# A graph and expert network on one core: residual and last bias moved out of TensorE in the second gather, and one product per block for the edges' places

## What was changed

In the second gather the two products that put b2b and the residual x into `psO` are gone. VectorE adds `psO` to the block of x instead, and the statistics and the normalization read x from SBUF; ScalarE's copy of `psO` into x (`keep`) is gone too. b2b is added to x, a block per turn, by VectorE in the first gather.

In the edge stage the two selector products per block are replaced by two more rows (the high and low part of the counts) below the 125 rows of the marks, brought there by two DMAs, with 256 and 1 in the matching rows of `rank`. ScalarE no longer builds the selectors `sel`. The load of x and what follows in its queue now waits until the destination keys have landed.

```diff
@@ edges
+        rank, rankf, lane = sb("rank", [P, P], BF16), sb("rankf", [P, P], F32), sb("lane", [P, 3], F32)
-        sel = sb("sel", [NB, 2, NB, P], BF16)
...
+            s.wait_ge(d_in, 16)
             s.dma_start(c.x[:, 0:NB - 1, :], x[0:(NB - 1) * P, :].rearrange("(b p) d -> p b d", p=P)).then_inc(x_in, 16)
...
+            s.wait_ge(split_done, 1)
+            for q in range(2):
+                s.dma_start(hot1[PP + q:PP + q + 1, :, :], split[:, q, :]).then_inc(moved, 16)
             s.wait_ge(recs, 1)
...
-            v.scalar_tensor_tensor(rank[:, :], c.ident[:, :], -FAR, c.tri[:, :], ALU.mult, ALU.add).then_inc(made, 1)
+            v.scalar_tensor_tensor(rankf[:, :], c.ident[:, :], -FAR, c.tri[:, :], ALU.mult, ALU.add)
+            v.tensor_scalar(lane[:, 0:1], c.part[:, :], float(PP), None, ALU.is_lt)
+            v.tensor_scalar(lane[:, 1:2], c.part[:, :], float(PP), 256.0, ALU.is_equal, ALU.mult)
+            after(v.tensor_scalar(lane[:, 2:3], c.part[:, :], float(PP + 1), None, ALU.is_equal))
+            after(v.tensor_tensor(lane[:, 1:2], lane[:, 1:2], lane[:, 2:3], ALU.add))
+            v.tensor_scalar(rank[:, :], rankf[:, :], lane[:, 0:1], lane[:, 1:2], ALU.mult, ALU.add).then_inc(made, 1)
...
             t.wait_ge(split_done, 1)
-            t.wait_ge(made, 3)
+            t.wait_ge(made, 1)
+            t.wait_ge(moved, 32)
             def place(b):
                 if b >= 2:
                     t.wait_ge(nearer, b - 1)
                 w = psR[:, b % 2, 0:EP]
-                t.matmul(w, rank[0:PP, :], hot(1, b), start=True, stop=False)
-                for q in range(2):
-                    ins = t.matmul(w, sel[:, q, b, :], split[:, q, :], start=False, stop=(q == 1))
-                ins.then_inc(ranked, 1)
+                t.matmul(w, rank[0:PP + 2, :], hot1[0:PP + 2, b, :], start=True, stop=True).then_inc(ranked, 1)
...
-            a.activation(sel[:, 0, :, :], eye, ACT.Copy, scale=256.0).then_inc(made, 1)
-            a.copy(sel[:, 1, :, :], eye).then_inc(made, 1)
@@ gather_gin1
+                s.dma_start(bo[:, :], b2b.partition_broadcast(P)).then_inc(eps_in, 16)
...
-            gather_sums(v, m, regs, late=late)
+            def biased(i):
+                x = flat(c.x[:, bass.ds(i - 2, 1), :])
+                v.tensor_tensor(x, x, bo[:, :], ALU.add)
+            gather_sums(v, m, regs, biased, late)
@@ gather_gin2, TensorE
+            t.sem_inc(kept, 1)
...
                 if z == 0:
-                    t.load([reg], c.order[0][0:1, bass.ds(i, 1)])
-                    blk = t.snap(reg, min_val=0, max_val=NB - 1)
-                    t.wait_ge(normed, i - 1)
-                    t.matmul(psO[:, 0:D], c.ones[0:1, :], bo[:, :], start=True, stop=False)
-                    t.matmul(psO[:, 0:D], c.ident[:, :], flat(c.x[:, bass.ds(blk, 1), :]), start=False, stop=False)
+                    t.wait_ge(kept, i - 1)
                     t.wait_ge(act, i)
                 for k in (2 * z, 2 * z + 1):
-                    ins = t.matmul(psO[:, 0:D], hT[:, k * P:(k + 1) * P], w[:, k, :], start=False, stop=(k == HC - 1))
+                    ins = t.matmul(psO[:, 0:D], hT[:, k * P:(k + 1) * P], w[:, k, :], start=(k == 0), stop=(k == HC - 1))
@@ gather_gin2, ScalarE
-            def keep(i):
-                a.load([ahead], c.order[0][0:1, bass.ds(i, 1)])
-                blk = a.snap(ahead, min_val=0, max_val=NB - 1)
-                a.wait_ge(st_done, i - 1)
-                a.copy(flat(c.x[:, bass.ds(blk, 1), :]), psO[:, 0:D]).then_inc(kept, 1)
...
             def norm(i):
+                a.load([ahead], c.order[0][0:1, bass.ds(i, 1)])
+                blk = a.snap(ahead, min_val=0, max_val=NB - 1)
...
-                a.activation(pay[:, :], psO[:, 0:D], ACT.Identity, bias=shift[:, 0:1], scale=rs[:, 0:1]).then_inc(normed, 1)
+                a.activation(pay[:, :], flat(c.x[:, bass.ds(blk, 1), :]), ACT.Identity, bias=shift[:, 0:1], scale=rs[:, 0:1]).then_inc(normed, 1)
@@ gather_gin2, VectorE
             def after(i):
+                v.load([own], c.order[0][0:1, bass.ds(i, 1)])
+                x = flat(c.x[:, bass.ds(v.snap(own, min_val=0, max_val=NB - 1), 1), :])
                 v.wait_ge(down, i - 1)
-                v.bn_stats(st[:, :], psO[:, 0:D]).then_inc(st_done, 1)
+                v.tensor_tensor(x, psO[:, 0:D], x, ALU.add).then_inc(kept, 1)
+                v.wait_ge(kept, i)
+                tick(v, m.ticks)
+                v.bn_stats(st[:, :], x).then_inc(st_done, 1)
```

More of the change, by code:

```diff
@@ L159, in edges @@
         pick = sb("pick", [P, 2 * NB - 1], BF16)
-        rank = sb("rank", [P, P], BF16)
-        sel = sb("sel", [NB, 2, NB, P], BF16)
+        rank, rankf, lane = sb("rank", [P, P], BF16), sb("rankf", [P, P], F32), sb("lane", [P, 3], F32)
+        assert PP + 2 <= P
         seen, offs = sb("seen", [NB, EP], F32), sb("offs", [NB, EP], F32)
@@ L183, in edges @@
                  "totals", "meta_done", "cols", "past_done", "spread", "ranked", "nearer", "tallied", "begun", "capped", "fell", "befores",
-                 "step", "recs", "copied", "stored", "st_done", "mv_done", "sd_done", "shifted", "scanned", "next_in")
+                 "step", "recs", "copied", "stored", "st_done", "mv_done", "sd_done", "shifted", "moved", "scanned", "next_in")
         (filled, d_in, s_in, w_in, x_in, iota_done, marked, counted, made, split_done, numbered, totals, meta_done, cols,
          past_done, spread, ranked, nearer, tallied, begun, capped, fell, befores, step, recs, copied, stored, st_done, mv_done, sd_done,
-         shifted, scanned, next_in) = (sem(n) for n in names)
+         shifted, moved, scanned, next_in) = (sem(n) for n in names)
         block = cx.enter_context(nc.Block())
@@ L422, in _ @@
             a.dma_start(wt[0:PP, :], weight.rearrange("(p t) -> p t", t=EP)).then_inc(w_in, 16)
-            eye = c.ident[0:NB, 0:NB].rearrange("p (b o) -> p b o", o=1).to_broadcast([NB, NB, P])
-            a.activation(sel[:, 0, :, :], eye, ACT.Copy, scale=256.0).then_inc(made, 1)
-            a.copy(sel[:, 1, :, :], eye).then_inc(made, 1)
             a.wait_ge(s_in, 16)
@@ L1525, in turns_of, with gather_gin1 @@
             turn(i)
-def gather_gin1(nc, sh, c, table, table2, w1a, b1a, w1b, b1b, w2a, eps2):
+def gather_gin1(nc, sh, c, table, table2, w1a, b1a, w1b, b1b, w2a, eps2, b2b):
     D, NB, H = sh.D, sh.NB, sh.HG
@@ L1540, in gather_gin1 @@
         ba, bb = sb("ba", [P, HC], F32), sb("bb", [P, HC], F32)
-        scale = sb("scale", [P, 2], F32)
+        scale, bo = sb("scale", [P, 2], F32), sb("bo", [P, D], F32)
         xin = sb("xin", [P, D], F32)
@@ L1674, in late @@
             def late():
-                v.wait_ge(eps_in, 16)
+                v.wait_ge(eps_in, 32)
                 v.tensor_scalar(scale[:, 1:2], scale[:, 0:1], 1.0, None, ALU.add).then_inc(scaled, 1)
-            gather_sums(v, m, regs, late=late)
+            def biased(i):
+                x = flat(c.x[:, bass.ds(i - 2, 1), :])
+                v.tensor_tensor(x, x, bo[:, :], ALU.add)
+            gather_sums(v, m, regs, biased, late)
 def gather_sums(v, m, regs, after=None, late=None, finish=None):
@@ L1712, in gather_sums, with gather_gin2 @@
             after(i)
-            finish(i)
-def gather_gin2(nc, sh, c, dram, table, b2a, w2b, b2b, wg, bg, ew1):
+            if finish:
+                finish(i)
+def gather_gin2(nc, sh, c, dram, table, b2a, w2b, wg, bg, ew1):
     D, NB, H, X = sh.D, sh.NB, sh.HG, sh.X
@@ L1728, in gather_gin2 @@
         hin, hT = free[:, HC * D:HC * D + H], free[:, HC * D + H:HC * D + 2 * H]
-        bh, bo = sb("bh", [P, HC], F32), sb("bo", [1, D], F32)
+        bh = sb("bh", [P, HC], F32)
         wgt, bgt = sb("wg", [P, KC, X], F32), sb("bg", [1, X], F32)
@@ L1744, in _ @@
                 s.dma_start(bh[:, :], b2a.rearrange("(h p) -> p h", p=P)).then_inc(w_in, 16)
-                s.dma_start(bo[:, :], b2b.rearrange("(o n) -> o n", o=1)).then_inc(w_in, 16)
                 s.dma_start(wgt[:, :, :], wg.rearrange("(k p) n -> p k n", p=P)).then_inc(w_in, 16)
@@ L1769, in _ @@
         def _(t):
-            reg = t.alloc_register("pe_g2")
             t.sem_inc(act, 1)
+            t.sem_inc(kept, 1)
             t.sem_inc(normed, 1)
@@ L1776, in rows_in @@
                 if isinstance(i, int) and i == 2:
-                    t.wait_ge(w_in, 80)
+                    t.wait_ge(w_in, 64)
                 t.wait_ge(picked, i - 1)
@@ L1838, in _ @@
             ahead, own = a.alloc_register("ac_g2a"), a.alloc_register("ac_g2b")
-            a.wait_ge(w_in, 80)
-            def keep(i):
-                a.load([ahead], c.order[0][0:1, bass.ds(i, 1)])
-                blk = a.snap(ahead, min_val=0, max_val=NB - 1)
-                a.wait_ge(st_done, i - 1)
-                a.copy(flat(c.x[:, bass.ds(blk, 1), :]), psO[:, 0:D]).then_inc(kept, 1)
+            a.wait_ge(w_in, 64)
             def root(i):
@@ L1873, in network @@
                 if not (isinstance(i, int) and i == 2):
```

(16 more changed lines are left out.)

## What the kernel has to compute

```python
x = x + gnn0(layernorm(x), src, dst, edge_weight)     # weighted neighbour sums, two 256x256 products
x = x + ffn0(layernorm(x))                            # experts, 256 -> 512 -> 256
x = x + gin(layernorm(x), src, dst)
x = x + ffn1(layernorm(x))                            # top 2 of 8 experts, 256 -> 1024 -> 256

def gin(x, src, dst):
    h = (1 + eps1) * x + segment_sum(x[src], dst)     # first gather, rows of 256
    h = relu(relu(h @ W1a + b1a) @ W1b + b1b)         # 256 -> 512 -> 512
    h = (1 + eps2) * h + segment_sum(h[src], dst)     # second gather
    return relu(h @ W2a + b2a) @ W2b + b2b            # the product with W2a is made before the sum: rows of 512
```

## The kernel as it stood

| | |
|---|---|
| time, median of 3 | 2650.96 us (2649.03 to 2652.55) |
| the profiled execution | 2650.22 us |
| its span in the trace | 2648.4 us |
| PE busy | 2269.8 us (86%) |
| POOL busy | 1483.4 us (56%) |
| DVE busy | 1196.5 us (45%) |
| ACT busy | 1144.0 us (43%) |
| mean granted TensorE clock | 0.889 |

### Its profile

How to read it: one execution, slowest core, us unless ns; L and a number is a source line. 1 busy time by engine, 2 the same in 40 slices (tenths; PEclk the granted TensorE clock), 3 DMA queues, 4 the chain that set the end, 5 groups by cost and what they waited for, 6 DMA issues and landing times. The chain is left out here.

```text
span 2648.4 us, 52630 instructions
## 1 busy us (share of the span) xinstructions
PE 2269.8 (86%) x10505; PEld 1563.9 (59%) x10506; DVE 1196.5 (45%) x3505; ACT 1144.0 (43%) x3213; POOL 1483.4 (56%) x1557
## 2 busy tenths in 40 slices
PE   6777778774998799698998986989999976999998
PEld 2344444433886688366666663444444435999997
DVE  7444444442665233444444443555666645222222
ACT  5365555554776356122222213444545533333332
POOL 0377777775333211677777774776777743444443
PEclk7677776766999899699999998999999997999999
DMA  2133333335995100433333345776777766221221
GB/s 70 36 105 103 103 102 99 100 100 177 301 296 177 40 17 25 134 117 120 117 117 121 117 112 131 235 250 230 222 216 218 216 151 188 35 34 33 37 35 23
DMA packets 221467, 335.03 MB, mean 127 GB/s; under 512 B 100785, under 2 KB 131077, under 8 KB 221274
## 3 DMA queue, kind: packets, MB, share of 16 engines
q0 software_dynamic: 83968, 228.83, 29.6%
q1 hardware_dynamic: 137174, 105.07, 13.1%
q10 hardware_dynamic: 260, 0.40, 0.1%
HBM read 258.97 MB, written 79.45 MB: 128 GB/s over the span
## 5 line engine op out<-in xcount | busy, mean ns | idle before, releaser
L1462 POOL DMA_INDIRECT g_grows<-table,g_idx x832 | 786.7, 946 | 332.4 <-issue 201.0
L1474 PE MATMUL g_psA<-g_grows,g_hot 128*128 128x256 f32 (+1 forms) x1664 | 674.7, 520 | 115.8 <-DMA g_grows<-table,g_idx 83.0
L785 POOL DMA_INDIRECT spread_rows<-pay,placei x416 | 404.7, 973 | 198.8 <-ACT pay L721 108.6
L1474 PEld LDWEIGHTS g_psA<-g_grows,g_hot 128*128 128x128 f32 x1664 | 291.2, 197 | 379.5 <-issue 165.9
L1517 DVE TENSOR_TENSOR e<-g_psA,e 128x512 f32 x416 | 287.6, 691 | 202.5 <-PE g_psA L1474 148.6
L1517 DVE TENSOR_TENSOR xn<-g_psA,xn 128x256 f32 x416 | 175.9, 423 | 256.9 <-PE g_psA L1474 230.5
L656 PE MATMUL psG<-e,hotT 128*128 x1248 | 260.2, 351 | 15.8 <-ACT pay L721 5.2
L612 DVE TENSOR_SCALAR hot<-row,base,rec_w 128x128 bf16<-128x128 f32 x416 | 151.1, 364 | 216.8 <-DMA spread_rows<-pay,placei 195.8
L2284 POOL DMA_INDIRECT out_dram<-e_y,token_to x56 | 118.0, 2107 | 228.6 <-DVE e_y L2255 221.2
L2224 ACT ACTIVATE e_hT<-e_psH,eb 128x128 f32<-128x128 f32 x448 | 127.6, 368 | 256.9 <-PE e_psH L2172 256.8
L721 ACT ACTIVATE pay<-psG,rec_w 128x256 f32<-128x256 f32 x416 | 194.3, 474 | 96.7 <-PE psG L656 73.3
(11 more groups left out here) (340 smaller groups left out, 3031.4 us busy)
## 6 DMA issues: line engine op xcount, KB each, us to landing
r_rows<-spread_rows SPq DMA_DIRECT2D x225, 257.0 KB, 3.3
e<-in_L_ffn_W_dram SPq DMA_DIRECT2D x16, 1024.0 KB
g_grows<-table,g_idx POOLq DMA_INDIRECT x832, 3.5
rec_w<-records SPq DMA_DIRECT2D x416, 2.0 KB
spread_rows<-pay,placei POOLq DMA_INDIRECT x416
table<-g_out SPq DMA_DIRECT2D x25, 256.0 KB
tokens<-g_pay SPq DMA_DIRECT2D x25, 128.0 KB
x<-in_x_dram SPq DMA_DIRECT2D x1, 3072.0 KB
```

Source lines behind the costliest of these rows:

```text
L785: g.indirect_dma_start(dram.spread, bass.IndirectOffsetOnAxis(ap=place[:, j:j + 1], axis=0), pay[:, j, :], None, bounds_check=sh.E - 1, oo ...
L1462: g.indirect_dma_start(m.rows[:, j, :], None, m.table, bass.IndirectOffsetOnAxis(ap=m.idx[:, j:j + 1], axis=0)).then_inc(m.row_in[j], 16)
L1474: t.matmul(m.psA[:, j % m.B, 0:m.F], m.hot[:, j, :], m.rows[:, j, :], start=True, stop=True).then_inc(m.summed, 1)
```

## Measured

New time over old: 0.9939, so faster.

The kernel after the change takes 2633.86 us (median of 4, 2632.26 to 2636.6) against 2649.99 us before (median of 4 beside it): ratio 0.9939, interval 0.9927 to 0.9951, 16.1 us less. The forecast was 2635 us. The profiled executions took 2650.2 us before and 2636.6 us after.

A forecast was written before the change was run, and what follows sets the result against it. VectorE's waits for keys and TensorE bound the edge stage; GpSimd's fetches would set the second gather's turn. Edge stage minus 8.5 us, second gather minus 8, first gather plus 1: minus 15.5 us, to 2635 us, between 2622 and 2647.

The forecast's parts named there:

- One product per block in the edge stage: Edge stage: one product per block hides behind VectorE; about ten of 25 blocks are paced by TensorE, 5.5 us off.
- The copies of the counts: Edge stage: the two copies of the split counts hide behind other VectorE work, costing at most 1 us.
- Keys earlier: Edge stage start: holding x back brings the destination keys from 10.24 to about 6.5 us; 3.5 us off.
- Second gather, forecast 8 us: Second gather: GpSimd sets the turn once two products go; 4 us of waits and 4 us of lag won.
- GpSimd's waits for the index copy: Second gather: GpSimd waits 23 us in 21 waits for VectorE's index copy, 6 us of it ordinary; 4 us won.
- TensorE's lag behind the last fetch: Second gather's end: TensorE trails the last fetch by some 5 us; 4 us of it won.
- the turn of 20.4 us: Second gather: TensorE's turn put at about 20.4 us, against 20.0 us for GpSimd's row fetches.
- The first gather, forecast plus 1 us: First gather: the bias add of about 0.4 us fits the slack ahead of its index copy; plus 1 us.
- The way to the other side: Add delays index copy, 25 second-gather turns grow 0.65 us each (16 us), x stalls statistics: 2657 us; slower 0.05.
- The stall of the statistics by the later load of x: Part of the way to the other side: x, started later, stalls the statistics for some 4 us.

## Looking back

### Why the prediction was right, and where its terms were off

**Main cause.** Two stages became shorter. The edge stage ends 8.4 us earlier, mostly because VectorE no longer waits for three products a block. With the edge stage of the change alone the kernel took 2643.0 us beside 2651.7 us. In the second gather the fetches take 10.1 us less, because GpSimd is stopped for less time while the eight loads of expert weights run: beyond its own 1.25 us a fetch, 16.6 us were lost before and 6.5 us after. With the weight loads moved behind the last turn, the fetches took 518.95 us without the change and 518.82 us with it, so the second gain exists only beside these loads. That it comes from TensorE's lighter turn alone is not shown: with the two products put back, 7.4 us of it were gone again, but by another loss than the old one.

**One product per block in the edge stage, forecast 5.5 us: right in kind, measured 6.5 us.** From VectorE's scan of the counts to the last place record it took 51.3 us before (25.41 to 76.69 us) and 44.8 us after (23.50 to 68.32 us). A block cost TensorE 1.22 us and VectorE 0.63 us; afterwards six folds ran in 3.67 us. VectorE's waits for these products between 50 and 80 us fell from 9.1 to 3.5 us, which is 5.6 of the 6.5 us. The copies of the counts, at most 1 us in the forecast, cost nothing on the path: TensorE waited 2.46 us for them while VectorE was at other work.

**Keys earlier, forecast 3.5 us: mis-sized.** The marks started at 8.31 us instead of 10.24 us, 1.9 us earlier, not at 6.5 us. Without the wait that holds the load of x back they start at 9.10 us. Most of the wait for the keys was never competition with x: about 5 us from their issue at 3.27 us to their use stay when x is held back.

**Second gather, forecast 8 us: the sum was close, its two halves were not.** The prediction took 4 us from GpSimd's waits for the index copy and 4 us from TensorE's lag behind the last fetch. The lag did not move: from the start of the last fetch to that of the last product on its rows it was 10.0 us before, 9.9 us after, and 9.9 us with the two products put back. The whole gain lies in the waits: the time lost between fetches fell by 10.1 us, two and a half times the 4 us forecast for them. One step that failed was to read the lag as a backlog that a faster TensorE works off. The other was the turn of 20.4 us given to TensorE against 20.0 us for GpSimd: with the two products still in it and the weight loads moved away, only 0.2 us were lost in 26 turns, so TensorE's turn did not exceed GpSimd's.

What sets the waits is a chain that the prediction did not follow. An expert load makes rows land late, up to 7.7 us after their fetch where the median is 3.8 us, TensorE waits up to 3 us for them, its granted clock falls (0.72 in a window of 12 us where it is 1.00 in the same window after the change), four products take 1.91 instead of 1.03 us, and GpSimd stops, since VectorE copies the next eight indices only when it is through with all earlier tiles: 4 to 6 us pass between the starts of two fetches, 1.25 us otherwise. Before there were four such stops, one at every second load, each behind a wait of 2.3 to 3.1 us and a fall of the clock. After there were one of 3.2 us and one of 4.2 us between starts of fetches, each behind a wait of 2.1 us and a fall; at the other loads TensorE waited 1.4 us or less for rows, its clock stayed full, and the delays were under 2.1 us. That the default state of TensorE's clock is the throttled one, and that activity releases it, is what the Trainium skill says (TensorE: Matmul & The Clock Gate, "What's actually happening"); by that rule, the trace agrees, with 0.93 over 150 us of the stage with loads and 1.00 without them.

With the two products put back on TensorE, 13.9 us were lost, 7.4 us more than after the change, and the kernel took 6.8 us more. But 5.5 us of the 13.9 us were eleven delays of 0.5 us, most of them two turns apart and seven of them after the last load, because the old products and VectorE's new add together made TensorE's turn 20.3 us. Only the first load still caused a stop; at the other seven TensorE waited for no late rows, though both products were there. So the removed products pay for the room that the new add needs, and they are not shown to be what ended the other three stops. What did, VectorE's add that now holds TensorE up for 1.7 us instead of 0.6 us ahead of the late rows, or ScalarE's copy that is gone, stays open, as does how much of a stop is the late rows and how much the half clock: no run put the copy back or moved the add alone.

**The first gather, forecast plus 1 us: right in sign, measured plus 1.9 us, by another cause.** The prediction asked only whether the bias add fits into the slack before the index copy. It does, but 14 fetches that GpSimd was issuing beside it took 1.04 to 1.20 us instead of 0.95 us: each had begun 0.05 to 0.2 us after the add, and was held until the add's end. With the bias read from PSUM none did, and the fetches were back at 518.7 us. A further 1.2 us lies between the two gathers and is no effect of the change: that stretch was 31.8 us after against 30.6 us before, and 32.3 to 32.6 us in two other traces without any change in the first gather.

**The way to the other side, 0.65 us more in each of 25 turns: half true.** VectorE's add and its handshake do delay TensorE, by 1.1 us in a turn with loads. As long as TensorE has lost its two products nothing shows in the fetches (0.1 us lost with the loads moved away), and with the products back it shows as 0.5 us in every second turn. The condition was one that the change itself removes. The stall of the statistics by the later load of x, the other 4 us of this way, did not come: they started without a wait. The 2657 us named for it do not follow from its parts either; 16 and 4 us above the forecast sum make 2655 us.

### What to carry to other kernels

Work taken off the busiest engine pays only where that engine is waited for: 35 us of products in the second gather came with a gain of 10 us, and in the stretches without weight loads of nothing. Look for where the waits lie in time before sizing such a gain; four stops beside eight large loads are another matter than a turn that is too long. When removed work is put back to test a cause, compare the shape of the loss too: here most of the time came back and three of the four stops did not. And when work moves to VectorE beside an engine that issues indirect fetches without a gap, an instruction with both inputs in SBUF can hold a fetch up; here reading one input from PSUM took that away, 2 us in the stage and too little to see in the whole time.

### What the runs showed of the hardware

- A VectorE add of 128x256 fp32 (0.42 us) with both inputs in SBUF lengthened the indirect fetch that GpSimd was issuing from 0.95 us to 1.04 to 1.20 us, 14 times in 25 turns; with one input in PSUM and the same duration it did not, in any of 416 fetches. The order decided: the 14 adds had begun 0.05 to 0.2 us before the fetch, and each fetch ended 0.82 us after the add's end; nine adds that began 0.03 us before a fetch or later, while it ran, cost it nothing. The Trainium skill names this pair (GPSIMD Engine Reference, section Key points: GpSimd shares its SBUF interfaces with VectorE, with contention for instructions with two SBUF inputs). By that rule, the traces agree. The fetch grew by 0.1 to 0.25 us and not by the whole 0.42 us of the add, because part of the add was over when the fetch began.
- Eight loads of 1 MB beside indirect fetches that set the pace cost 16.6 us before the change, and 0.2 us were lost without them. Beside a load rows landed up to 7.7 us after their fetch, where the median was 3.8 us. GpSimd's own issue kept its 1.25 us; the loss stood in a few stops, each behind late rows or products at half speed.
- A wait of 2.1 to 3.1 us for late rows in the midst of dense products was each time followed by a fall of the granted clock to half, six times in the traces of the kernels before and after; at the other loads, with waits of 1.4 us or less for rows, it stayed full.
